# Eight array tiles for an attention's small products, and a new order of one body

## The chip, the core and the metric

One core of one Trainium2 chip runs the kernel. The metric is the device time of one execution in microseconds. The engines are named as the profile names them: PE (TensorE, the 128 x 128 array; PEld is its loading of weights), DVE (VectorE), ACT (ScalarE), POOL (GpSimd) and SP (SyncE, which here only issues transfers). Each runs its own instructions strictly in the order in which the program gives them, and they wait for each other at semaphores.

## What is computed

Eight batches of 256 tokens with 128 features go through one global attention of 16 heads (with a tanh score and bit terms), and then through six layers of local attention and a feed-forward net. Nearly all the time, and all of the change, is in the six layers. Cut to what matters, a layer is:

```python
def attn_layer(x, Wqkv, qs, ksc, Wo):              # 16 heads of 64, windows of 32
    q, k, v = split(x @ Wqkv)
    q, k = rotary(l2norm(q) * qs), rotary(l2norm(k) * ksc)
    # each window of 32 queries sees the 64 keys of its own and the last window
    sim = einsum('bhwie,bhwje->bhwij', q_windows, k_windows) * 8.0
    attn = softmax(where(mask, -max, sim), -1)
    return einsum('bhwij,bhwje->bhwie', attn, v_windows) @ Wo

def ffn_layer(x, g, bln, W1, b1, W2, b2):
    a, gate = split(layernorm(x, g, bln) @ W1 + b1)
    return a * gelu(gate) @ W2 + b2

for i in range(6):
    x = attn_layer(shift_tokens(x), ...) + x
    x = ffn_layer(shift_tokens(x), ...) + x
```

## The kernel before, in words

The global stage (`build_global`) ends after about 345 us and isn't touched. `build_layers` works through 48 pairs of a layer and a batch. They are pipelined over bodies: `step(n, ...)` of each engine is written once and handles four pairs at a time, in four stages. F is the first half of pair n: the raw products for q and k and their norms. A is the attention of pair a = n-1, C the output projection and the mean and variance of pair t = n-2, E the feed-forward net of pair r = n-3. Bodies 3 to 47 hold all four stages (45 of them); bodies 0 to 2 and 48 to 50 hold some. In a body the order of the calls in `step` is the order on that engine; there are five such lists, written by hand or by a program, and semaphores alone tie them together.

What the calls do in one body, with the engine:

- `raw(n, l, u)` on PE (L1275): unit u of eight, 128 tokens by 512 columns of q or k, in three matmuls. Two units are in flight (`rawb[:, u % 2]`). ACT squares it (`square`, L930), DVE multiplies it with the rotation's table (`rotate`, L1114) and sums the squares of two units (`sum_squares`), POOL adds the two parts (`add_turned`). At the body's end DVE takes the roots of all norms (`roots`).
- `apply_norms(a, u)` on POOL multiplies unit u by its norms; `transpose_qk(a, u)` on PE (L1303) turns it with four transpositions into half of the bank pair `wide`, and `copy_qk(a, u)` on ACT (L936) copies that to qT or kT. Unit u needs the copy of unit u-2, which used the same half.
- `scores(a, g)` on PE (L1314), for a group g of four heads: first the mask as one matmul of the full array (identity by `wmask`), then 32 small products (4 heads, 8 windows) of 64 rows by 32 columns, added to the mask in bank `scb[:, g % 2]`. Each becomes two instructions, so a group has 64. The place in the array is `tile_position=(64 * (h % 2), 32 * h)` for head h, four different tiles of the eight that 64 x 32 tiles make.
- `center(a, g)` on DVE (L1143) takes the maximum and subtracts, `probs(a, g)` on ACT (L953) the exponential, `transpose_probs` on PE four transpositions back into `scb`, `copy_pT` on ACT the copy, `weigh_values(a, g)` on PE (L1335) 32 small products with V (64 instructions again, in four tiles: row 64 * (at % 2), column 32 * (u % 4)), `take_o` on DVE (L1151) divides by the sum and frees `wide`.
- `values` (four product units for V, two of them in the next body), `transpose_o`, `copy_oT` (L962), `project_out` for stage C; `align` (ACT, L988) copies x for the layer norm after DVE's `add_attention`; `means`, `variances`.
- Stage E: `spread_root`, `norm_x`, three times `hidden` (PE, two matmuls of 256 columns), `gelu` (ACT, L1000) and `gate` (DVE, L1175), then `ffn_out` (PE) and `add_ffn`. `hidden(r, 2)` needs the bank of `hidden(r, 0)`, so `gate(r, 0)` must be done. ACT has to load the table of Gelu before the first gelu, and that of Exp before the first exponential of a body: two loads a body.

## Time and profile before

| | us |
|---|---|
| median of 3 runs | 2168.49 |
| lowest, highest | 2164.99, 2172.03 |
| the profiled execution | 2160.48 |
| its span, first to last instruction | 2158.7 |
| one body (35.40 us stretch): PE busy | 34.63 |
| same stretch: DVE, ACT, POOL busy | 29.19, 23.05, 21.42 |

The page gives each engine's busy time over the whole span. The windows view gives the same for a stretch, with PE's granted clock (1.00 is full speed). The timeline lists instructions in order of time; equal ones that follow each other are merged, with their count, and in square brackets stands how long the engine was idle before and which instruction ended that. Matmuls are pipelined, so a matmul's duration is longer than the time until the next one starts; times between two starts say how long a piece holds PE.

### The profile page before, as it was taken

How to read it: one execution, taken by the hardware profiler on the slowest of the kernel's cores; microseconds unless marked ns; L12 is line 12 of the kernel's file. 1: busy time of each engine (PE TensorE's matmuls, PEld its weight loads, DVE VectorE, ACT ScalarE, POOL GpSimd, SP SyncE). 2: the span in 40 equal slices, each digit the busy share in tenths (PEclk: the TensorE clock that was granted, in tenths of full speed). 3: DMA queues.
4: the chain of work that ended last, by engine and by line, in shares of the span. 5: the costliest groups of instructions: out<-in, count | busy, mean ns of one | idle time of the engine just before them, and what ended most of it. 6: DMA issues, size and time to landing. Idle time of an engine off the chain costs nothing. (4 is left out here: it accounts for less than half of the span.)

```text
span 2158.7 us, 83480 instructions
## 1 busy us (share of the span) xinstructions
PE 1941.3 (90%) x33353; PEld 1546.6 (72%) x33353; DVE 1716.5 (80%) x3079; ACT 1327.9 (62%) x2485; POOL 1112.6 (52%) x1423
## 2 busy tenths in 40 slices
PE   4888860799999999999999999999999999999993
PEld 3555540577877878887788888787878887878872
DVE  6898864777788888787878888888888888888864
ACT  3776651465666666666575766666666666666651
POOL 3000001765667565666565766566665667565630
PEclk8688775899999999999999999999999999999997
DMA  2000001110102110102010111010210101110100
GB/s 65 13 19 29 29 31 43 48 37 19 35 17 70 33 35 17 35 17 73 28 35 17 35 56 46 17 35 20 70 37 26 32 20 33 40 35 17 35 19 20
DMA packets 27859, 72.24 MB, mean 33 GB/s; under 512 B 7139, under 2 KB 12686, under 8 KB 27022
## 3 DMA queue, kind: packets, MB, share of 16 engines
q1 hardware_dynamic: 25726, 70.29, 10.9%
q10 hardware_dynamic: 2064, 1.05, 0.2%
q8 instruction: 40, 0.66, 0.1%
q14 instruction: 29, 0.24, 0.0%
HBM read 21.22 MB, written 5.37 MB: 12 GB/s over the span
## 5 line engine op out<-in xcount | busy, mean ns | idle before, releaser
L1122 DVE TENSOR_TENSOR cs<-rawb,rots 128x1024 f32<-128x1024 f32 x384 | 463.9, 1218 | 147.9 <-ACT sq L934 141.6
L870 POOL TENSOR_TENSOR part<-cs 128x256 f32<-128x256 f32 x384 | 283.0, 737 | 484.7 <-DVE cs L1122 481.4
L879 POOL TENSOR_TENSOR part<-part,nrm 128x512 f32<-128x512 f32 x384 | 392.5, 1049 | 29.6 <-DVE nrm L106 29.3
L934 ACT ACTIVATE sq<-rawb 128x512 f32<-128x512 f32 x384 | 229.0, 596 | 197.8 <-PE rawb L1287 191.6
L871 POOL TENSOR_TENSOR part<-cs 128x256 f32<-128x256 f32 x384 | 280.8, 731 | 0.0
L1311 PE MATMUL wide<-idf,part 128*128 128x128 f32 x1536 | 225.8, 275 | 5.3 <-POOL part L879 2.7
L955 ACT ACTIVATE pr<-pr 128x512 f32<-128x512 f32 x192 | 121.2, 631 | 175.2 <-DVE pr L1148 175.1
L1345 PEld LDWEIGHTS wide<-V,pT 64*32 64x32 f32 x12288 | 187.4, 106 | 56.6 <-issue 56.6
L1126 DVE TENSOR_REDUCE nrm<-sq 128x16 f32<-128x1024 f32 x192 | 227.9, 1207 | 0.0
L1285 PE MATMUL rawb<-wh,xh 128*128 128x512 f32 x384 | 186.2, 485 | 43.8 <-POOL xl L854 28.6
L1345 PE MATMUL wide<-V,pT 64*32 64x65 f32 x12288 | 215.2, 218 | 9.5 <-issue 5.0
L1325 PEld LDWEIGHTS scb<-kT,qT 64*32 64x32 f32 x12288 | 180.0, 107 | 59.0 <-issue 59.0
L1325 PE MATMUL scb<-kT,qT 64*32 64x64 f32 x12288 | 211.3, 218 | 1.7 <-issue 1.7
L1311 PEld LDWEIGHTS wide<-idf,part 128*128 128x128 f32 x1536 | 180.9, 141 | 33.7 <-POOL part L879 6.0
L1147 DVE TENSOR_REDUCE mx<-scb 128x8 f32<-128x512 f32 x192 | 132.7, 691 | 79.3 <-PE scb L1325 79.1
L1366 PE MATMUL tb<-OT,wo 128*128 128x256 f32 x768 | 181.3, 379 | 0.0
L950 ACT ACTIVATE V<-scb 128x512 f32<-128x512 f32 x192 | 115.0, 599 | 95.2 <-PE scb L1301 95.1
L1366 PEld LDWEIGHTS tb<-OT,wo 128*128 128x128 f32 x768 | 141.9, 190 | 19.1
L1287 PE MATMUL rawb<-wh,xl 128*128 128x512 f32 x384 | 152.6, 397 | 0.0
L1286 PE MATMUL rawb<-wl,xh 128*128 128x512 f32 x384 | 151.9, 396 | 0.0
L960 ACT ACTIVATE pT<-scb 128x512 f32<-128x512 f32 x192 | 115.1, 599 | 59.1 <-PE scb L1332 59.1
L1157 DVE TENSOR_TENSOR O<-wide,rden 128x512 f32<-128x512 f32 x192 | 132.7, 691 | 6.7 <-DVE rden L1156 0.2
(211 smaller groups left out, 3975.9 us busy)
## 6 DMA issues: line engine op xcount, KB each, us to landing
V<-V SPq DMA_DIRECT2D x96, 390.0 KB, 4.0
stage<-w_qkv_dram SPq DMA_DIRECT2D x6, 1536.0 KB, 8.9
V<-V SPq DMA_DIRECT2D x48, 130.0 KB, 3.5
scratch<-g_osb SPq DMA_DIRECT2D x8, 512.0 KB, 2.6
wo<-w_o_dram SPq DMA_DIRECT2D x6, 512.0 KB, 9.4
w<-w_dram SPq DMA_DIRECT2D x6, 384.0 KB, 3.1
w<-w_dram SPq DMA_DIRECT2D x6, 192.0 KB, 2.9
g_oc<-scratch SPq DMA_DIRECT2D x32, 32.0 KB
```

What stands on the lines that cost most here:

```text
L870: nc.gpsimd.tensor_tensor(dst[:, :, 0, :], c[:, :, 0, :], s[:, :, 1, :], ALU.add)
L871: nc.gpsimd.tensor_tensor(dst[:, :, 1, :], c[:, :, 1, :], s[:, :, 0, :], ALU.add).then_inc(added, 1)
L879: nc.gpsimd.tensor_tensor(p3, p3, nrm[:, 2, UH * u:UH * u + UH].unsqueeze(2).to_broadcast([P, UH, HD]), ALU.mult).then_inc(scaled, 1)
L934: nc.scalar.activation(sq[:, u % RING, :], rawb[:, u % 2, :], ACT.Square).then_inc(squared, 1)
L1122: nc.vector.tensor_tensor(dst, src, tab, ALU.mult).then_inc(turned, 1)
L1126: nc.vector.tensor_reduce(nrm[:, 0, UH * u:UH * u + 2 * UH], sq[:, u % RING:u % RING + 2, :].rearrange("p k (h d) -> p (k h) d", d=HD), AX ...
L1285: mm(ps, x_hi, wh[:, cols], start=True, stop=False)
L1287: mm(ps, x_lo, wh[:, cols], start=False, stop=True).then_inc(raw_ready, 1)
L1311: last = nc.tensor.transpose(wide[:, u % 2, P * c:P * c + P], part[:, u, P * c:P * c + P], idf[:])
L1325: last = mm(scb[m0:m0 + WIN, g % 2, KW * at:KW * at + KW], qT[r0:r0 + HD, c, WIN * u:WIN * u + WIN], kT[r0:r0 + HD, c, WIN * u:WIN * u + K ...
L1345: last = mm(wide[q0:q0 + WIN, u // 4, VW * h:VW * h + VW], pT[k0:k0 + KW, g % 2, at // 2, WIN * h:WIN * h + WIN], V[k0:k0 + KW, at // 2, G ...
L1366: last = mm(tb[:, 1, 0:T], wo[:, c, :], OT[:, c, :], start=c == 0, stop=c == QC - 1)
```

## The change

Two things are changed, both in `build_layers`.

The first is the small products. `scores` now takes a pair of groups at once (0 and 1, then 2 and 3). The odd group of a pair uses the other four tiles: head h of group g stands at column 32 * (h ^ g % 2) (`probs_at`). The products of both groups alternate, group by group, for each window. The mask is put in by eight matmuls of 64 x 32 tiles, 512 columns each, instead of two of the full array. `scores(a, 0)` waits for the whole of V's copies instead of one earlier bank. In `weigh_values` the second four windows go to column 32 * (u % 4 ^ 2), so that all eight tiles are used in turn; the rows of O in that half then stand in another order, which `copy_oT` undoes with a reversed view.

The second is the order of the body on all four engines: raw units stand in pairs, FFN's last product (`ffn_out`) stands in the middle of the transpositions of q and k, `hidden(r, 0)` and `hidden(r, 1)` follow each other, a value product stands before the last weighing, and so on. On ACT `align` goes ahead of the copies of q and k, `gelu` 0 and 1 come together, and squares 4 and 5 stand before the first exponential.

The code, cut to its core (`scores` in full, of the lists PE's middle):

```diff
+        def probs_at(g, h):
+            return h ^ g % 2
...
-                nc.scalar.activation(OT[:, c:c + 4, P * i:P * i + P], wide[:, k % 2, :].rearrange("p (c q) -> p c q", c=4),
-                                     ACT.Copy).then_inc(ot_copied, 1)
+                if i == 0:
+                    dst, src = OT[:, c:c + 4, 0:P], wide[:, 0, :].rearrange("p (c q) -> p c q", c=4)
+                else:
+                    dst = OT[:, c:c + 4, P:T].rearrange("p c (a q) -> p c a q", a=2)
+                    src = wide[:, 1, :].rearrange("p (c a q) -> p c a q", c=4, a=2)[:, :, ::-1, :]
+                nc.scalar.activation(dst, src, ACT.Copy).then_inc(ot_copied, 1)
...
-            def scores(a, g):
-                if g in (0, 2):
-                    pe.wait_ge(tq_copied, a * NUN + (NUN // 2 if g == 0 else NUN))
-                if g < 2:
-                    pe.wait_ge(v_copied, a * NV + 3 + g)
+            def score_tile(g, h):
+                return HD * (h % 2), WIN * probs_at(g, h)
+
+            def scores(a, pair):
+                wait_apart(pe, cleared, tq_copied, a * NUN + (NUN // 2 if pair == 0 else NUN))
+                if pair == 0:
+                    wait_apart(pe, cleared, v_copied, a * NV + NV)
                 else:
-                    pe.wait_ge(pt_copied, a * NG + g - 1)
-                mm(scb[:, g % 2, :], idb[:], wmask[:], start=True, stop=False)
+                    wait_apart(pe, cleared, pt_copied, a * NG + 2)
+                groups = (2 * pair, 2 * pair + 1)
+                for g in groups:
+                    for h in range(GN):
+                        r0, m0 = score_tile(g, h)
+                        mm(scb[m0:m0 + WIN, g % 2, :], idb[r0:r0 + HD, r0:r0 + WIN], wmask[r0:r0 + HD, :], start=True, stop=False,
+                           tile_position=(r0, m0))
                 for at, u in enumerate(BLOCKS):
-                    for h in range(GN):
-                        c, r0, m0 = 2 * g + h // 2, HD * (h % 2), WIN * h
-                        last = mm(scb[m0:m0 + WIN, g % 2, KW * at:KW * at + KW], qT[r0:r0 + HD, c, WIN * u:WIN * u + WIN],
-                                  kT[r0:r0 + HD, c, WIN * u:WIN * u + KW], start=False, stop=at == NB32 - 1, tile_position=(r0, m0))
-                last.then_inc(s_ready, 1)
+                    for g in groups:
+                        for h in range(GN):
+                            c, (r0, m0) = 2 * g + h // 2, score_tile(g, h)
+                            last = mm(scb[m0:m0 + WIN, g % 2, KW * at:KW * at + KW], qT[r0:r0 + HD, c, WIN * u:WIN * u + WIN],
+                                      kT[r0:r0 + HD, c, WIN * u:WIN * u + KW], start=False, stop=at == NB32 - 1, tile_position=(r0, m0))
+                        if at == NB32 - 1:
+                            last.then_inc(s_ready, 1)
...
                 for h in range(GN):
+                    p0 = WIN * probs_at(g, h)
                     for at, u in enumerate(BLOCKS):
-                        k0, q0 = KW * (at % 2), WIN * (u % 4)
-                        last = mm(wide[q0:q0 + WIN, u // 4, VW * h:VW * h + VW], pT[k0:k0 + KW, g % 2, at // 2, WIN * h:WIN * h + WIN],
+                        k0, q0 = KW * (at % 2), WIN * (u % 4 ^ 2 * (u // 4))
+                        last = mm(wide[q0:q0 + WIN, u // 4, VW * h:VW * h + VW], pT[k0:k0 + KW, g % 2, at // 2, p0:p0 + WIN],
...
```

PE's list after the change, in one line: values 2, transpose_o 0 and 1, values 3, transpose_o 2, project_out 0, transpose_o 3, raw 0 and 1, project_out 1, spread_root, raw 2 and 3, transpose_qk 0 and 1, hidden 0 and 1, transpose_qk 2 and 3, hidden 2, scores pair 0, transpose_qk 4, raw 4 and 5, transpose_qk 5, ffn_out, transpose_qk 6 and 7, transpose_probs 0 and 1, means, weigh 0, scores pair 1, weigh 1, raw 6 and 7, transpose_probs 2, variances, weigh 2, transpose_probs 3, values 0, weigh 3, values 1. DVE's list: rotate 0 and 1, add_attention, norm_x, sum_squares 0, rotate 2, gate 0, sum_squares 2, rotate 3, gate 1 and 2, center 0 and 1, rotate 4, sum_squares 4, rotate 5, add_ffn, deviate, take_o 0, center 2, take_o 1, center 3, rotate 6, take_o 2, rotate 7, take_o 3, sum_squares 6, roots.

What stands on PE around the first scores of a full body, before (L1399, L1400 are the third hidden unit, L1321 the mask, L1325 the products, L1311 a transposition unit, L1285 a raw unit's start; the rows with REGISTER_ALU only reckon a semaphore's count):

```order
L1399 MATMUL tb<-xn,w 128x256
L1400 MATMUL tb<-xn,w 128x256
L1318 REGISTER_ALU
L1321 MATMUL scb<-wmask,idb 128x512
L1325 MATMUL scb<-kT,qT 32x64 x32
L1304 REGISTER_ALU
L1311 MATMUL wide<-idf,part 128x128 x4
L1318 REGISTER_ALU
L1321 MATMUL scb<-wmask,idb 128x512
L1325 MATMUL scb<-kT,qT 32x64 x32
L735 REGISTER_ALU
L1285 MATMUL rawb<-wh,xh 128x512
```

And at the same place after the change (L1415, L1416 the third hidden unit, L1333 the masks, L1339 the products of a pair):

```order
L1415 MATMUL tb<-xn,w 128x256
L1416 MATMUL tb<-xn,w 128x256
L90 REGISTER_ALU
L1333 MATMUL scb<-wmask,idb 32x512 x8
L1339 MATMUL scb<-kT,qT 32x64 x64
L1309 REGISTER_ALU
L1316 MATMUL wide<-idf,part 128x128 x4
L1285 REGISTER_ALU
L735 REGISTER_ALU
L1290 MATMUL rawb<-wh,xh 128x512
L1291 MATMUL rawb<-wl,xh 128x512
L1292 MATMUL rawb<-wh,xl 128x512
```

Both groups' products now stand in one piece with eight masks ahead, and the transposition that stood between them comes behind, followed by two raw units in place of one.

What stands on ACT ahead of the first exponential of a full body, before (L992 and L993 are `align`, L955 the exponential with its table load, L943 a copy of q or k, L934 a square):

```order
L992 ACTIVATE xf<-X 64x256
L993 ACTIVATE xf<-X 64x256
L954 REGISTER_ALU
L955 ACT_TABLE_LOAD
L955 ACTIVATE pr<-pr 128x512
L938 REGISTER_ALU
L943 ACTIVATE qT<-wide 128x4x128
L931 REGISTER_ALU
L934 ACTIVATE sq<-rawb 128x512
```

And after (L939 a square, L948 a copy of q or k, L960 the exponential):

```order
L939 ACTIVATE sq<-rawb 128x512
L943 REGISTER_ALU
L948 ACTIVATE qT<-wide 128x4x128
L936 REGISTER_ALU
L939 ACTIVATE sq<-rawb 128x512
L959 REGISTER_ALU
L960 ACT_TABLE_LOAD
L960 ACTIVATE pr<-pr 128x512
L943 REGISTER_ALU
L948 ACTIVATE qT<-wide 128x4x128
L959 REGISTER_ALU
L960 ACTIVATE pr<-pr 128x512
```

The squares of raw units 4 and 5, with a copy between them, now stand ahead of the table load and the first exponential; before, one square stood behind them.

On ACT ahead of the first gelu, before (L950 a copy of V, L1005 the gelu):

```order
L934 ACTIVATE sq<-rawb 128x512
L948 REGISTER_ALU
L950 ACTIVATE V<-scb 128x8x64
L938 ISA
L943 ACTIVATE qT<-wide 128x4x128
L938 REGISTER_ALU
L943 ACTIVATE qT<-wide 128x4x128
L1002 ISA
L1003 ISA
L1005 ACT_TABLE_LOAD
L1005 ACTIVATE gl<-tb,fpar 128x256
```

And after (L1002 and L1003 are `align`, L1015 the gelu):

```order
L939 ACTIVATE sq<-rawb 128x512
L1002 ACTIVATE xf<-X 64x256
L1003 ACTIVATE xf<-X 64x256
L943 ISA
L948 ACTIVATE qT<-wide 128x4x128
L936 REGISTER_ALU
L939 ACTIVATE sq<-rawb 128x512
L943 REGISTER_ALU
L948 ACTIVATE qT<-wide 128x4x128
L1012 ISA
L1013 ISA
L1015 ACT_TABLE_LOAD
```

Two squares (of raw units 2 and 3) and `align` now come between the first squares and the load of the Gelu table.

## Rows read from the trace of the kernel before

**Rows 1.** The page, part 1: busy us (share of the span) xinstructions.

```profile
PE 1941.3 (90%) x33353; PEld 1546.6 (72%) x33353; DVE 1716.5 (80%) x3079; ACT 1327.9 (62%) x2485; POOL 1112.6 (52%) x1423
```

**Rows 2.** Windows: stretch, length, busy PE, PEld, DVE, ACT, POOL; granted clock, DMA, GB/s.

```profile
50.00:345.00 295.00, 227.89 (x1558) 146.89 (x1558) 238.71 (x749) 183.17 (x403) 12.40 (x15) 0.74 0.07 23
1291.40:1326.80 35.40, 34.63 (x661) 28.55 (x660) 29.19 (x47) 23.05 (x42) 21.42 (x28) 1.00 0.14 43
2100.00:2110.00 10.00, 7.70 (x105) 6.64 (x101) 3.52 (x14) 2.75 (x6) 0.00 (x0) 1.00 0.02 4
```

**Rows 3.** Timeline of PE, raw units of two bodies: start, duration, instruction, count, idle before.

```profile
1292.48 0.47 PE L1285 MATMUL rawb<-wh,xh 128*128 128x512 f32 x1 [0.51 <-POOL xl L854]
...
1293.94 1.89 PE L1366 MATMUL tb<-OT,wo 128*128 128x256 f32 x8
1295.67 0.60 PE L1311 MATMUL wide<-idf,part 128*128 128x128 f32 x4
1296.10 0.61 PE L1387 MATMUL tb<-dg,ones 128*128 128x128 f32 x4
...
1577.05 0.47 PE L1285 MATMUL rawb<-wh,xh 128*128 128x512 f32 x1 [0.51 <-POOL xl L854]
```

**Rows 4.** Timeline until 1312.36 (products, weight loads) and until 1312.40 (products).

```profile
1312.29 0.26 PE L1325 MATMUL scb<-kT,qT 64*32 64x64 f32 x4
1312.29 0.15 PEld L1325 LDWEIGHTS scb<-kT,qT 64*32 64x32 f32 x8 [0.23 <-issue]
...
1312.29 0.32 PE L1325 MATMUL scb<-kT,qT 64*32 64x64 f32 x8
```

**Rows 5.** Timeline of PE around two groups' scores and one weighing.

```profile
1302.00 0.38 PE L1321 MATMUL scb<-wmask,idb 128*128 128x512 bf16 x1
...
1303.34 0.66 PE L1311 MATMUL wide<-idf,part 128*128 128x128 f32 x4
...
1311.97 0.39 PE L1321 MATMUL scb<-wmask,idb 128*128 128x512 bf16 x1
1312.29 1.10 PE L1325 MATMUL scb<-kT,qT 64*32 64x64 f32 x64
1313.19 1.11 PE L1345 MATMUL wide<-V,pT 64*32 64x65 f32 x64
1314.22 0.39 PE L1321 MATMUL scb<-wmask,idb 128*128 128x512 bf16 x1
```

**Rows 6.** Timeline of PE in the global stage, row tiles and column tiles.

```profile
300.87 0.79 PE L577 MATMUL g_addb<-g_bits_s,g_left 64*128 64x256 f32 x4
...
302.31 0.66 PE L596 MATMUL g_ob<-g_pT,g_val 128*32 128x256 f32 x4
```

**Rows 7.** Timeline of ACT in the first half of that body.

```profile
1297.80 1.28 ACT L1005 ACT_TABLE_LOAD   x1
1299.16 0.47 ACT L1005 ACTIVATE gl<-tb,fpar 128x256 f32<-128x256 f32 x1
1299.60 0.60 ACT L943 ACTIVATE kT<-wide 128x512 f32<-128x512 f32 x1
1300.09 0.59 ACT L934 ACTIVATE sq<-rawb 128x512 f32<-128x512 f32 x1
...
1302.58 0.40 ACT L992 ACTIVATE xf<-X 64x256 f32 x1
...
1305.01 0.63 ACT L955 ACTIVATE pr<-pr 128x512 f32<-128x512 f32 x1 [0.31 <-DVE pr L1148]
1305.55 0.58 ACT L943 ACTIVATE qT<-wide 128x512 f32<-128x512 f32 x1
```

**Rows 8.** Timeline of DVE and PE, last two groups of that body.

```profile
1313.45 0.69 DVE L1147 TENSOR_REDUCE mx<-scb 128x8 f32<-128x512 f32 x1 [0.42 <-PE scb L1325]
...
1315.71 0.69 DVE L1147 TENSOR_REDUCE mx<-scb 128x8 f32<-128x512 f32 x1
...
1319.41 1.11 PE L1345 MATMUL wide<-V,pT 64*32 64x65 f32 x64
```

More of the change, by code:

```diff
@@ L1028, in step @@
                     copy_values(a, 3)
+                if F:
+                    square(n, 2)
+                if C:
+                    align(t, bt)
+                if A:
                     copy_qk(a, 0)
+                if F:
+                    square(n, 3)
+                if A:
                     copy_qk(a, 1)
@@ L1075, in step @@
                     square_dev(t)
+                if F:
+                    square(n, 6)
                 if A:
```

109 lines of the change are left out of this document (44 added, 65 removed).

## The prediction

> **What bounds the kernel now.** I read the page's busy shares first, then one body of the layers, because the share of the span mixes stages. Over the span PE is busy 90%, DVE 80%, ACT 62%, POOL 52% [rows 1]. One body in the middle lasts 35.40 us; in it PE is busy 34.63 us, DVE 29.19, ACT 23.05, POOL 21.42, at a granted clock of 1.00 [rows 2]. So PE's own order is the limit: the next body starts when PE has got through this one. Bodies are regular: from one first raw product at 1292.48 to the one eight bodies later at 1577.05 are 284.57 us, 35.57 us a body [rows 3]. PE waits only briefly, 0.51 us before that first product, for POOL's split of x [rows 3]. There are 45 full bodies; three at the start and three at the end are partial.
>
> **What the eight tiles save on PE.** A group's scores are 64 instructions in 64x32 tiles. Four start together at 1312.29, and no fifth by 1312.36; by 1312.40 there are eight [rows 4]. All 64 take 0.90 us (1312.29 to 1313.19), 0.056 us for each round of four [rows 5]. The round is thus the time of one product in its own tile, and the four starts fill about 0.02 to 0.03 us of it. With all eight tiles in use a round can hold eight: 128 instructions of a pair of groups in 16 rounds, 0.90 us, and the 64 of a weighing in 8 rounds, 0.46 us and some 0.13 at the end, where they take 1.03 now (1313.19 to 1314.22) [rows 5].
>
> Whether eight do run at once, no row shows. It needs two row tiles above one column strip to work together, and four column strips fed from the same rows. In the global stage two 64-row tiles of all 128 columns run as pairs: four such products of 256 columns are through in 0.79 us; and four 32-column tiles that share all 128 rows are through in 0.66 us [rows 6]. In turn, at the 0.216 us that a 256-column instruction of the output projection takes (eight in 1.73 us, 1293.94 to 1295.67 [rows 3]), four would need 0.87 us before the last one's latency. So both halves of the claim have a row, and I take the full gain; the other end is no gain, the rounds of four as now.
>
> The Trainium skill speaks against this change in one place. In [rows 4] eight weight loads have started by 1312.36, two for each of the four tiles, while the first four products are still in flight; four tiles have only two row groups, so these loads overlap products of their own row group. TensorE: Matmul & The Clock Gate, Part 3 (The mechanism), says that a weight load overlaps a matmul in flight only where the row group differs; by it, eight tiles in two row groups would gain nothing, which is rival 2 below with its time. The trace does not bear the rule out for four tiles, so I give it little weight.
>
> The masks: one full-width product stands before each group now; mask and products of a group take 1.34 us alone (1302.00 to 1303.34) and 1.22 beside weighings (1311.97 to 1313.19), 0.32 of it until the products start [rows 5]. The change puts eight mask products in the same eight tiles, once for a pair. Side by side they cost about one mask, 0.25; in turn they would cost eight times that, which I hold unlikely by [rows 6]. A pair then costs 0.25 + 0.90, and some 0.23 for changing tile size at both ends where it stands alone: 1.38 instead of 2 x 1.34; between weighings 1.15 instead of about 2.5. Four weighings save about 0.45 each. In all PE loses 1.3 + 1.4 + 1.8 = 4.5 us of work a body, to about 30.1. DVE has 29.2 busy and about 0.8 of short gaps between dependent steps, so it is as full as PE. If work alone set the time, 45 x 4.5 = 200 us would go.
>
> **What the order gives back.** It won't, because at 30 us no engine covers the waits any more. I walk one body of the new order, from its first raw product (time 0), with durations of before, along the waits that end last.
>
> To the FFN's third hidden unit. PE does two raw units (1.46), half a projection (1.73), the spreading product (four instructions, like a transposition unit's 0.43) and a raw unit (0.73) [rows 3], so ACT gets raw unit 2 at 4.35 + 0.28 of hand-over (0.26 from PE to DVE in [rows 8], rounded up). ACT now has in this order: square 0.49, align 0.83 (two pieces of 0.40), copy 0.48, square 0.49, copy 0.60, and then the load of the Gelu table, 1.28 us [rows 7]. The activation (0.47, 0.1 after the load) ends at 9.37; DVE's gate, of the same size, at 9.92; hidden unit 2 may start at about 10.06. PE, with one more raw unit (0.73), four transposition units (0.43 each) and two hidden units (0.87 each, half of the projection's eight instructions), is there at 8.54. It waits **1.5 us**. Before, the same load is over at 1299.08 and the Gelu starts at 1299.16, while PE has other units to do [rows 7]. Hidden unit 2 ends at 10.93.
>
> To the last transposition unit. Scores pair 1.38, one transposition unit 0.43, two raw units 1.46: raw unit 5 is there at 14.20. ACT squares units 4 and 5 with a copy between them, loads the Exp table (1.30), does the first exponential (0.54), and only then copies unit 5 of q and k (0.60) [rows 7], which transposition unit 7 needs (it writes the same half of the bank). With the square of unit 4 begun before raw unit 5 ends, that is 3.69 after raw unit 5: 17.89. PE's other work there (units 5 and 6 at 0.43, FFN's last product, six 256-column instructions, 1.30) is done 2.16 after it. It waits **1.5 us**. Before, the Exp table is loaded ahead of its exponential, with no square before it that waits for a raw unit.
>
> To the end. Unit 7, two transpositions of probabilities, ACT's copies: weighing 0 starts 1.98 later, 19.87 (a wait of 0.4), takes 0.50; scores pair 1.15; hand-over 0.26 (1313.19 to 1313.45); DVE's center and output of a group 2.26 (1313.45 to 1315.71); from the last center to the last weighing 3.57, where before it is 3.70 (1315.71 on DVE to 1319.41 on PE, 0.13 of it a busy PE) [rows 8]. The last weighing starts at 27.61. From there to the next first raw product it is 1292.48 + 35.57 - 1319.41 = 8.64 now; 0.45 goes with the faster weighing, about 0.75 and 0.4 with the value product and the variances that the new order puts earlier: 7.0. The body lasts **34.6 us**, 0.97 less than 35.57. PE waits about 4.5 of it.
>
> POOL's steps move too, but its 21.4 us leave room: unit 7's norms need unit 3's rotation (about 12 on this clock) and are done about 15, before 17.89. The roots at the body's end are followed by POOL's prepare and norms as now, and PE first needs them 5.1 after the first raw product, when POOL has long begun. The copies of O in another order keep their size (0.6); I cost them at nothing. The new wait of scores for the whole of V costs nothing: that copy ends 3 us after the first raw product, 8 before the scores.
>
> **Sum.** 45 x 0.97 = 44, and about 4 for the scores and weighings of the three partial bodies that have them (they wait for other things too): 48 us. The profiled execution took 2160.48, with a span of 2158.7, and would come to 2112; the median of the three runs is 2168.49, 0.4% more, and the runs lie 7 us apart. From the median I forecast 2121 us. A measurement of this kernel can tell about 0.3% from no change, 6.5 us, that is 2162 to 2175.
>
> **Rivals.**
> 1. The waits are shorter. My walk lets two table loads fall into PE's path, 1.5 us each. If they get out of it by half through slack that I don't see, a body takes 33.1: 45 x 2.47 + 4 = 115, 2053 us. For it: every link is serial, and I added each hand-over. Against: the links are measured. Chance 0.15.
> 2. Slower: the eight tiles run in rounds of four, by the skill's rule or another limit in the array. Four pieces lie on the walked chain: two pairs (0.90 each) and two weighings (0.46 each), 2.72 us. With none of the gain a body takes 37.3, 1.75 more than now, times 45 is 79: 2247 us. It turns the sign from the point where 0.97 of the 2.72 is lost, some 36%. Chance 0.09.
> 3. Half the gain: the starts follow each other at the 7 ns seen in [rows 4], 4 in about 0.026 us, and eight of them just fill a round; if the queue can't keep that pace over 128 instructions, rounds take half as long again. Half of 2.72 is 1.36: 36.0 a body, 0.39 more than now, 2186 us. Chance 0.14.
> 4. A further wait of about 1 us that I did not see, or each hand-over 0.1 longer: no change, 2165. For it: at 30.1 of work on PE and 30 on DVE there is no engine left that hides it. Chance 0.10.
> 5. PE idles enough for a lower clock. In the global stage, with PE busy 77% of the time, the mean granted clock was 0.74; near the end, with 7.70 of 10 us busy, it stayed 1.00 [rows 2]. At 87% I give it 0.04; over 2300 us.
>
> **How the numbers follow.** The forecast has 0.48: 2121, with half a microsecond a body either way 2098 to 2144. Below lies rival 1, above rivals 4, 3, 2 and 5. The range of 8 in 10 leaves out the two slow cases (0.13) and the far side of rival 1: 2047 to 2192. Faster by over 0.3%: 0.47 of the forecast, 0.15, and 0.04 of the others: 0.66. Within 0.3%: 0.01 of the forecast, 0.06 of rival 4 and 0.03 of rival 3: 0.10. Slower: 0.24.
>
> **What would show it.** In the profile after: a pair's 128 instructions in about 0.9 us and eight starts in the first 0.06 us (else rival 2 or 3); a PE gap of over 1 us before the third hidden unit, put down to DVE's gate, and one before the last transposition unit of q and k, put down to ACT's copy (else rival 1); bodies of 34.6 us; clock 1.00 throughout. I am wrong if PE stays as dense as now while bodies get shorter, or if its small products take the time they take today.

## The result, and the profile after

The changed kernel takes 2188.05 us (median of four runs, 2184.59 to 2190.75) beside 2166.74 for the kernel before (2164.24 to 2172.03). The ratio is 1.0094, with a 95% interval of 1.0069 to 1.0119: slower by 0.9%, where I forecast 2121 and faster. The profiled execution took 2188.12 us, with a span of 2186.3.

Page, part 1, of after (busy us, share of the span, instructions), which answers to [rows 1]:

```profile
PE 1815.5 (83%) x33929; PEld 1454.2 (67%) x33929; DVE 1647.0 (75%) x3079; ACT 1312.8 (60%) x2485; POOL 1108.9 (51%) x1423
```

The window of one body of after, from a first raw product to the next (length; busy PE, PEld, DVE, ACT, POOL; granted clock, DMA share, GB/s), which answers to [rows 2]:

```profile
1273.25:1308.86 35.61, 31.92 (x672) 26.49 (x673) 27.74 (x46) 22.61 (x43) 21.42 (x29) 1.00 0.26 85
```

PE did lose work: 31.92 us busy in a body instead of 34.63. But it now stands still for 3.7 us of it, where it stood still for 0.8. The clock is 1.00 in both bodies, so it plays no part in them. The body lasts 35.61 us, as long as before (35.57 on average), and not the 34.6 of my walk.

Timeline of PE in that body of after (start us, duration, instruction, count, idle before and its releaser). L1290 is a raw product, L1415 a hidden unit of FFN, L1333 the masks and L1339 the score products of a pair of groups, L1316 a transposition unit of q and k, L1361 a weighing:

```profile
1273.25 0.47 PE L1290 MATMUL rawb<-wh,xh 128*128 128x512 f32 x1 [0.62 <-POOL xl L859]
...
1283.08 0.70 PE L1415 MATMUL tb<-xn,w 128*128 128x256 f32 x2 [1.13 <-DVE hid L1185]
...
1284.18 0.41 PE L1333 MATMUL scb<-wmask,idb 64*32 64x512 bf16 x8
1284.40 1.46 PE L1339 MATMUL scb<-kT,qT 64*32 64x64 f32 x128
1285.79 0.66 PE L1316 MATMUL wide<-idf,part 128*128 128x128 f32 x4
...
1287.67 0.60 PE L1316 MATMUL wide<-idf,part 128*128 128x128 f32 x4
...
1291.40 0.63 PE L1316 MATMUL wide<-idf,part 128*128 128x128 f32 x4 [1.41 <-ACT qT L948]
...
1293.54 0.85 PE L1361 MATMUL wide<-V,pT 64*32 64x65 f32 x64 [0.21 <-issue]
1294.31 0.41 PE L1333 MATMUL scb<-wmask,idb 64*32 64x512 bf16 x8
1294.52 1.46 PE L1339 MATMUL scb<-kT,qT 64*32 64x64 f32 x128
1295.78 0.86 PE L1361 MATMUL wide<-V,pT 64*32 64x65 f32 x64
...
1301.65 0.85 PE L1361 MATMUL wide<-V,pT 64*32 64x65 f32 x64
...
1308.86 0.47 PE L1290 MATMUL rawb<-wh,xh 128*128 128x512 f32 x1 [0.53 <-POOL xl L859]
```

Two things are to be seen here. Both long waits of my walk are there: 1.13 us before the third hidden unit, put down to DVE's gate, and 1.41 before the last transposition unit, put down to ACT's copy. And the small products are not as short as I took them: from masks to the next instruction, the first pair takes 1.61 us (1284.18 to 1285.79) and the second 1.47 (1294.31 to 1295.78), a weighing 0.77 (1293.54 to 1294.31).

Against my walk, with the body's first raw product as time 0:

| place | walk, us | measured, us | later than walked |
|---|---|---|---|
| third hidden unit starts | 10.06 | 9.83 | -0.23 |
| first pair starts | 10.93 | 10.93 | 0.00 |
| first pair ends | 12.31 | 12.54 | 0.23 |
| raw unit 5 is through | 14.20 | 14.42 | 0.22 |
| last transposition unit starts | 17.89 | 18.15 | 0.26 |
| first weighing starts | 19.87 | 20.29 | 0.42 |
| second pair ends | 21.52 | 22.53 | 1.01 |
| last weighing starts | 27.61 | 28.40 | 0.79 |
| next first raw product | 34.6 | 35.61 | 1.0 |

Up to the first weighing, where the order decides, the walk is right to 0.42 us in 20. The lag comes at three places, and at each of them small products run in eight tiles: 0.23 at the first pair, 0.59 at the first weighing and second pair, and 0.21 from the last weighing to the end. The other differences cancel: the third hidden unit starts 0.23 early and then takes 1.10 us where I had 0.87, 0.2 are lost between raw unit 5 and the first weighing, and 0.22 are made good between the second pair and the last weighing. So it is luck that the first pair starts just where I walked it.

How fast do the eight tiles run? Timeline of PE in after from 1294.5 until 1294.572, 1294.63, 1295.2 and 1295.6; the last number counts the score products that have started by then. The last line is PEld's until 1294.56, and counts the weight loads:

```profile
1294.52 0.25 PE L1339 MATMUL scb<-kT,qT 64*32 64x64 f32 x8
1294.52 0.31 PE L1339 MATMUL scb<-kT,qT 64*32 64x64 f32 x16
1294.52 0.91 PE L1339 MATMUL scb<-kT,qT 64*32 64x64 f32 x71
1294.52 1.30 PE L1339 MATMUL scb<-kT,qT 64*32 64x64 f32 x112
...
1294.52 0.14 PEld L1339 LDWEIGHTS scb<-kT,qT 64*32 64x32 f32 x8
```

Eight have started by 1294.572 and sixteen by 1294.63: these are full rounds of eight, 0.055 us each, as long as a round of four before [rows 4, 5]. So the array does run eight tiles at once, with two row groups only, and eight weight loads have started by 1294.56, while the first products are in flight; rival 2 and the rule behind it, that a weight load overlaps only products of another row group (the Trainium skill, TensorE: Matmul & The Clock Gate, Part 3, The mechanism), don't hold here. But between 1295.2 and 1295.6 only 41 products start, 9.8 ns each, where full rounds would give one every 7. The pace holds for two or three rounds and is then lost. This is what rival 3 said, and the time it gave, 2186 us, is near.

### The profile page after: what moved, and what is told of

It is laid out like the page before. It is cut to its first block and busy times, and to the rows that moved or that the text cites. A ratio compares the mean times of both kernels' runs of the same rounds, so it can differ in the third digit from the quotient of the medians.

```text
span 2186.3 us, 84773 instructions
## 1 busy us (share of the span) xinstructions
PE 1815.5 (83%) x33929; PEld 1454.2 (67%) x33929; DVE 1647.0 (75%) x3079; ACT 1312.8 (60%) x2485; POOL 1108.9 (51%) x1423
## 3 DMA queue, kind: packets, MB, share of 16 engines
q10 hardware_dynamic: 2064, 1.05, 0.2%
## 5 line engine op out<-in xcount | busy, mean ns | idle before, releaser
L939 ACT ACTIVATE sq<-rawb 128x512 f32<-128x512 f32 x384 | 227.4, 592 | 261.9 <-PE rawb L1292 261.7
L1316 PE MATMUL wide<-idf,part 128*128 128x128 f32 x1536 | 219.4, 276 | 68.6 <-ACT qT L948 67.5
L1316 PEld LDWEIGHTS wide<-idf,part 128*128 128x128 f32 x1536 | 177.8, 141 | 106.5 <-issue 77.8
L960 ACT ACTIVATE pr<-pr 128x512 f32<-128x512 f32 x192 | 120.7, 629 | 182.7 <-DVE pr L1156 182.1
L1290 PE MATMUL rawb<-wh,xh 128*128 128x512 f32 x384 | 170.7, 445 | 50.8 <-POOL xl L859 29.7
L1361 PE MATMUL wide<-V,pT 64*32 64x65 f32 x12288 | 167.1, 226 | 38.6 <-issue 35.5
L1361 PEld LDWEIGHTS wide<-V,pT 64*32 64x32 f32 x12288 | 139.9, 106 | 78.8 <-issue 78.6
L978 ACT ACTIVATE OT<-wide 128x512 f32<-128x512 f32 x192 | 109.4, 598 | 101.0 <-PE wide L1372 101.0
L955 ACT ACTIVATE V<-scb 128x512 f32<-128x512 f32 x192 | 114.8, 598 | 73.5 <-PE wide L1361 49.4
L1339 PE MATMUL scb<-kT,qT 64*32 64x64 f32 x12288 | 141.9, 225 | 9.8 <-issue 9.8
L1339 PEld LDWEIGHTS scb<-kT,qT 64*32 64x32 f32 x12288 | 140.4, 105 | 13.9 <-issue 10.6
L1415 PE MATMUL tb<-xn,w 128*128 128x256 f32 x288 | 92.1, 402 | 57.1 <-DVE hid L1185 53.5
```

The lines of the kernel that those rows point to most:

```text
L939: nc.scalar.activation(sq[:, u % RING, :], rawb[:, u % 2, :], ACT.Square).then_inc(squared, 1)
L1290: mm(ps, x_hi, wh[:, cols], start=True, stop=False)
L1316: last = nc.tensor.transpose(wide[:, u % 2, P * c:P * c + P], part[:, u, P * c:P * c + P], idf[:])
L1339: last = mm(scb[m0:m0 + WIN, g % 2, KW * at:KW * at + KW], qT[r0:r0 + HD, c, WIN * u:WIN * u + WIN], kT[r0:r0 + HD, c, WIN * u:WIN * u + K ...
L1361: last = mm(wide[q0:q0 + WIN, u // 4, VW * h:VW * h + VW], pT[k0:k0 + KW, g % 2, at // 2, p0:p0 + WIN], V[k0:k0 + KW, at // 2, GN * g + h, ...
```

## First experiments: the order or the tiles

My theory after the result had two halves. (a) The new order costs PE several microseconds a body, most of it through the two table loads on ACT (one for Gelu, one for Exp) that now stand on PE's path; the eight tiles give a part back. (b) The tiles give only a part because PE's stream of instructions can't be fed faster than about one in 4.15 ns, once what is queued has been used up (an estimate: behind the first rounds, eight products with their eight loads take 0.067 us at the quickest in the trace of after). The rivals: the order is harmless and the tiles are what costs; or the tiles contend in the array or the bank. The first four kernels ran together on one chip; the kernel before took 2162.65 us beside them. By a body's length I mean the mean over 32 bodies in the middle, from the first raw product of one to that of the next: 35.63 us before, 35.98 after. These means hold one long body, the ninth (37.7 us before, 42.0 after); most bodies take 35.5 and 35.7.

**The order alone.** The new order, with scores and weighings back in four tiles and a full-width mask for each group.

```diff
 def probs_at(g, h):
-    return h ^ g % 2
+    return h
 def scores(a, pair):
...
+    for g in (2 * pair, 2 * pair + 1):
+        mm(scb[:, g % 2, :], idb[:], wmask[:], start=True, stop=False)
+        for at, u in enumerate(BLOCKS):
+            for h in range(GN):
+                c, r0, m0 = 2 * g + h // 2, HD * (h % 2), WIN * h
```

> The changed kernel with its new order of the body, but scores and weighings in four tiles and one full-width mask per group, as in the kernel before. Theory (the new order alone costs time, the tiles give part of it back): a pair of groups costs 2 x 1.34 and 2 x 1.22 us again where it now takes 1.60 and 1.47, and two of the weighings on the walked chain 1.03 instead of 0.80; that is 2.5 us a body on top of 35.8, bodies of 37.5 to 38.3 us, 2250 to 2290 us. Rival (the order is harmless, the eight tiles are what costs): bodies of 35.6 us or less, 2167 us or less.

It took 2320.65 us, ratio 1.0719 [1.0662, 1.0777], with bodies of 38.98 us. The order by itself costs 3.35 us a body, 0.7 more than the top of what I expected, and the tiles give 3.0 of it back. The rival falls.

**The tiles alone.** The order of before, with pairs of groups in eight tiles where scores 0 and scores 2 stood.

```diff
                     scores(a, 0)
                     transpose_qk(a, 5, C)
-                    scores(a, 1)
...
                     weigh_values(a, 0)
-                    scores(a, 2)
+                    scores(a, 1)
                     weigh_values(a, 1)
-                    scores(a, 3)
```

> The kernel before with its own order of the body; only the small products go to eight tiles, with the pair of scores at the places where scores 0 and scores 2 stood. Theory (tiles give part of their gain, the order takes it): PE is the bound there, and loses 2.0 us on the pairs and 0.9 on the weighings, 2.9 a body; some of it turns into waits, so bodies of 33.0 to 34.6 us, 2050 to 2125 us. Rival (tiles contend in the array and cost more than they show): bodies of 35.6 us or more, 2167 us or more.

It took 2162.34 us, ratio 1.0003 [0.9978, 1.0028], with bodies of 35.46 us. Neither theory had this: the tiles gain nothing in the old order, though they cost nothing either. Timeline of PE around the second pair (L1342 the pair, L1364 a weighing, L1350 the transposition of a group's probabilities):

```profile
1310.38 1.46 PE L1342 MATMUL scb<-kT,qT 64*32 64x64 f32 x128
1311.64 0.86 PE L1364 MATMUL wide<-V,pT 64*32 64x65 f32 x64
1313.94 0.66 PE L1350 MATMUL scb<-idf,pr 128*128 128x128 f32 x4 [1.44 <-ACT pr L958]
```

That body's window, columns as above:

```profile
1290.63:1325.91 35.28, 32.30 (x672) 26.30 (x673) 29.29 (x47) 22.94 (x42) 21.57 (x28) 1.00 0.15 43
```

The row of all transpositions of probabilities (busy us, mean ns, idle us before them and its releaser):

```profile
L1350 PE MATMUL scb<-idf,pr 128*128 128x128 f32 x768 | 124.8, 285 | 89.9 <-ACT pr L958 89.5
```

PE's work fell from 34.63 to 32.30 us, and waits took its place. A group's way from the end of its scores over DVE and ACT to the transposition of its probabilities takes 2.30 us (1311.64 to 1313.94). Before, PE filled it with a weighing and the scores of the fourth group, 1.03 and some 1.3. Now that group's scores are already in the pair, and PE has only a weighing, 0.86.

**Both table loads early.** The changed kernel with two activations of one column on ACT, each of which makes its table load start while ACT has nothing else to do.

```diff
                     copy_values(a, 3)
+                if E:
+                    nc.scalar.activation(early[:, 0:1], idf[:, 0:1], ACT.Gelu)
...
                     gelu(r, 2)
+                if A:
+                    nc.scalar.activation(early[:, 1:2], idf[:, 0:1], ACT.Exp)
```

> The changed kernel with two activations of a single column added on ACT, one of Gelu after copy_values 3 and one of Exp after the third Gelu, so that both table loads start before the squares and copies that wait for PE. Theory (the two table loads on the path are what PE's two long waits are made of): the wait before the third hidden unit (1.13 us) and the one before the last transposition unit of q and k (1.3 to 1.6 us) shrink by 1 us or more each, bodies of 33.3 to 34.5 us, 2055 to 2115 us. Rival (other waits end at the same time): the loads move, the waits stay with other releasers, bodies of 35.3 us or more, 2165 us or more.

It took 2063.56 us, ratio to before 0.9519 [0.9472, 0.9566], with bodies of 33.29 us. Both waits are gone. All hidden units of FFN and all transposition units of q and k: first the two rows of after, then those of this kernel (the last part is idle time before them, with its releaser):

```profile
L1415 PE MATMUL tb<-xn,w 128*128 128x256 f32 x288 | 92.1, 402 | 57.1 <-DVE hid L1185 53.5 <-DVE xn L1181 3.6
L1316 PE MATMUL wide<-idf,part 128*128 128x128 f32 x1536 | 219.4, 276 | 68.6 <-ACT qT L948 67.5 <-POOL part L884 0.9
```

```profile
L1420 PE MATMUL tb<-xn,w 128*128 128x256 f32 x288 | 92.2, 402 | 3.9 <-DVE xn L1186 3.6 <-DVE hid L1190 0.3
L1321 PE MATMUL wide<-idf,part 128*128 128x128 f32 x1536 | 218.9, 276 | 5.1 <-ACT qT L949 3.1 <-POOL part L885 1.7
```

53.5 and 67.5 us fall to 0.3 and 3.1, 117.6 in all, and the run is 124.5 us shorter than after's (the kernel before took 2166.74 us beside after, 2162.65 beside this one). Why that is enough is seen on ACT: timeline of this kernel around the two loads (L1041 and L1061 are the one-column activations, L940 a square, L1016 the gelu, L961 the exponential):

```profile
1290.62 1.28 ACT L1041 ACT_TABLE_LOAD   x1
1291.92 0.20 ACT L1041 ACTIVATE early<-idf 128x1 f32<-128x1 f32 x1
...
1294.96 0.84 ACT L1016 ACTIVATE gl<-tb,fpar 128x256 f32<-128x256 f32 x2
...
1297.67 1.28 ACT L1061 ACT_TABLE_LOAD   x1
1298.96 0.20 ACT L1061 ACTIVATE early<-idf 128x1 f32<-128x1 f32 x1
1300.18 0.60 ACT L940 ACTIVATE sq<-rawb 128x512 f32<-128x512 f32 x1 [1.01 <-PE rawb L1297]
...
1301.62 0.64 ACT L961 ACTIVATE pr<-pr 128x512 f32<-128x512 f32 x1
```

The Exp load now lies in the time in which ACT waits for PE's raw unit 4, and 1.01 us of that wait are still left behind it.

## What limits eight tiles

Two kernels change the score products alone, with the same bytes loaded as weights or fewer, to tell a stream that is fed too slowly from tiles that contend.

**Half as many products, twice as wide.**

```diff
-for at, u in enumerate(BLOCKS):
+for at in range(4):
...
-    scb[m0:m0 + WIN, g % 2, KW * at:KW * at + KW], qT[r0:r0 + HD, c, WIN * u:WIN * u + WIN],
-    kT[r0:r0 + HD, c, WIN * u:WIN * u + KW]
+    scb[m0:m0 + WIN, g % 2, 2 * KW * at:2 * KW * at + 2 * KW], qT[r0:r0 + HD, c, WIN * at:WIN * at + WIN],
+    kT[r0:r0 + HD, c, WIN * at:WIN * at + 2 * KW]
```

> The changed kernel with half as many score products of twice the width: 64 instructions (32 loads' worth fewer pairs of load and product) of 128 columns for a pair of groups where there are 128 of 64; the same number of columns is streamed, and the scores are not those of the reference. Theory 1 (PE is fed one instruction every 4.15 ns at best once its queue is used up, and this limits eight tiles): half the instructions take about 0.53 us to feed, so the array's own rounds set the time, 8 rounds of about 0.08, and the products of a pair take 0.6 to 0.8 us. Theory 2 (the tiles contend for the array or the bank, by columns streamed): 1.1 us or more, as now (1.26 to 1.39).

Timeline of PE around the second pair:

```profile
1309.16 1.13 PE L1339 MATMUL scb<-kT,qT 64*32 64x128 f32 x64
1310.15 0.85 PE L1361 MATMUL wide<-V,pT 64*32 64x65 f32 x64
...
1309.16 0.91 PE L1339 MATMUL scb<-kT,qT 64*32 64x128 f32 x48
```

The last line counts the products that have started by 1309.80. A pair's products take 0.99 us until the next instruction (1.06 in the first pair), which lies outside both expectations. My round of 0.08 us was too short: eight products have started by 1309.25, sixteen by 1309.36, and 24 by 1309.47, a round each 0.11 us, twice that of 64 columns. The pace holds to the end: 48 products, six rounds, have started by 1309.80, and the last of the 64 starts 0.86 us behind the first. Eight rounds are 0.87, and the pair's 0.99 is that with the wait of the next instruction behind it, where 64-column products take 1.26 to stream the same columns against 0.90 in full rounds. So eight tiles keep full rounds all the way when a round of eight products and eight loads lasts 0.109 us, one instruction every 6.8 ns. That speaks for the stream and against tiles that contend by columns, but by a number that I had not set beforehand, so I put a second kernel beside it.

**As many products, half as wide.**

```diff
-    scb[m0:m0 + WIN, g % 2, KW * at:KW * at + KW]
+    scb[m0:m0 + WIN, g % 2, KW * at:KW * at + KW // 2]
-    kT[r0:r0 + HD, c, WIN * u:WIN * u + KW]
+    kT[r0:r0 + HD, c, WIN * u:WIN * u + KW // 2]
```

> The changed kernel with the same 128 score products of a pair of groups and their 128 weight loads, but each product only 32 columns wide in place of 64; the scores are not those of the reference. The products of half as many at twice the width took 0.99 to 1.06 us for a pair, where 8 rounds at the 0.109 us between the first two rounds of eight would be 0.87. Theory 1 (the stream of instructions feeds one per 4.15 ns once the queue is used up): the number of instructions is the same, so a pair takes 1.1 to 1.4 us, as with 64 columns (1.26 to 1.39). Theory 2 (eight tiles contend by the columns they stream): half the columns, 0.6 to 0.75 us.

Timeline of PE around a pair, then the products that have started by 1320.5 and by 1320.9:

```profile
1320.05 1.29 PE L1339 MATMUL scb<-kT,qT 64*32 64x32 f32 x128
1321.18 0.85 PE L1361 MATMUL wide<-V,pT 64*32 64x65 f32 x64
...
1320.05 0.66 PE L1339 MATMUL scb<-kT,qT 64*32 64x32 f32 x53
1320.05 1.05 PE L1339 MATMUL scb<-kT,qT 64*32 64x32 f32 x101
```

Half the columns save almost nothing: 1.14 us (1320.05 to 1321.18) instead of 1.26, and 1.24 instead of 1.39 in the first pair. In the steady stretch 48 products start in 0.40 us, one every 8.33 ns, each with its weight load: 4.17 ns an instruction. Contention by columns falls; behind the first rounds PE is not given its instructions faster than this. A third reading, that the loads alone can't follow each other faster than one in 8.33 ns, has the first round against it: eight loads start within 0.04 us there (1294.52 to 1294.56 in after), one in 5 ns. Over a longer stretch no run parts the loads from the products. With 64 columns the pace is 9.8 ns a product rather than 8.33. A full round allows 7.0, so 1.3 of the 2.8 ns lost is the feed by itself. The other 1.5 come where the stream, already late, also meets a tile that is still busy; I take that from the pauses between starts (behind the first four rounds of after, some eights of starts take 0.067 us, the pace of this run, and others 0.077 to 0.085), and have not tried it by itself. Nor does a run show why the first rounds go faster; that they were already queued is my reading.

The Trainium skill has a figure for this: TensorE: Matmul & The Clock Gate, Part 3 (Measured speedup vs the span model) gives about 4 ns for each further tile as the cost of issue. Within one round the trace agrees: eight products start within 0.04 us, 5 ns apart. Over a longer stretch it does not: there a tile costs 8.33 ns, 4.17 for each of product and weight load. In before, four tiles with a round of 0.056 us need one instruction every 7 ns, which PE is given; eight need one every 3.5, which it is given for two or three rounds only.

## Second round: where the rest is

**One table early.** The changed kernel with the Exp activation alone (the second of the two edits above).

> The changed kernel with the Exp table alone loaded early; the Gelu table stays where it was. Theory (the two waits lie one behind the other on PE's path, each with its own load): the wait before the last transposition units goes (1.6 us), the one before the third hidden unit stays at 1.1, bodies of 34.2 to 34.7 us, 2100 to 2125 us. Rival (the waits share slack, so that one alone gives little): bodies of 35.2 us or more, 2150 us or more.

It took 2125.77 us, ratio to before 0.9815 [0.9776, 0.9853] beside 2161.75, with bodies of 34.61: the bodies as expected, the time 0.8 us above the range. Each load costs about half: 1.37 us a body for Exp, another 1.32 for Gelu. The waits lie one behind the other, as I walked them.

**The order with early tables, in four tiles.** The kernel of the order alone with both one-column activations.

> The new order with the small products in four tiles and one mask per group, as in the run of the order alone (bodies of 38.98 us), and both table loads early. Theory (the 3.35 us a body that the order costs are mainly the two loads): 2.5 to 2.9 us a body go, bodies of 36.1 to 36.5 us, 2180 to 2215 us, so the order without the loads would be about as good as the old one. Rival (the order has other costs, which the loads cover in this version): bodies of 37.5 us or more, 2250 us or more.

2192.89 us, ratio 1.015 [1.0109, 1.019], bodies of 36.34 us. The loads are 2.64 of the 3.35 us a body that the new order costs. Without them it is still 0.7 us a body behind the old one, until the eight tiles are added.

**Early tables in the old order.** The kernel before with the two activations, and nothing else.

> The kernel before, with nothing changed but the two activations of one column on ACT that start the table loads early. Theory (in the old order PE has other work while the tables load): no change, bodies of 35.5 to 35.8 us, 2155 to 2175 us. Rival (a table load costs its 1.3 us in any order): bodies shorter by 1 us or more, 2120 us or less.

2158.45 us, ratio 0.9983 [0.9949, 1.0017], bodies of 35.64. A table load of 1.28 us cost nothing in the old order, where PE has other work, and its full length in the new one, where it doesn't. The bodies in one table (us, with the run's time behind):

| | old order | old, tables early | new order | new, tables early |
|---|---|---|---|---|
| four tiles | 35.63 (2162) | 35.64 (2158) | 38.98 (2321) | 36.34 (2193) |
| eight tiles | 35.46 (2162) | not run | 35.98 (2188) | 33.29 (2064) |

The eight tiles are worth 3.0 us a body in the new order, with or without early tables, and 0.2 in the old one.

**Filling the wait of the old order.** If the tiles' gain sits in PE's wait for the third group, raw units put there should bring it out. First both of the last raw units:

```diff
                     weigh_values(a, 1)
-                    transpose_probs(a, 2)
                 if F:
                     raw(n, l, 6)
+                    raw(n, l, 7)
+                if A:
+                    transpose_probs(a, 2)
+                if C:
+                    variances(t, E)
```

> The kernel before with eight tiles in its own order, and on PE both last raw units put ahead of the third transposition of probabilities, where PE waits 1.44 us for ACT's exponential (the variances then stand ahead of the third weighing, the first value product ahead of the fourth). Theory (in the old order the tiles' gain of 2.9 us of work a body turned into waits because PE has nothing left to do while a group goes from scores through DVE and ACT): the wait of 1.44 goes, 0.3 to 0.6 comes back ahead of the third weighing, so bodies of 34.2 to 34.7 us, 2105 to 2130 us. Rival (DVE's row of steps sets the end of the body): the wait moves to a later place, bodies of 35.1 us or more, 2150 us or more.

2365.61 us, ratio 1.0924 [1.0891, 1.0957]. This was a mistake of mine, not an answer. Raw unit 7 writes the half of the bank that unit 5 left, and DVE turns unit 5 only after the centers of the last two groups. Timeline of PE behind the wait:

```profile
1311.47 0.77 PE L1293 MATMUL rawb<-wh,xh 128*128 128x512 f32 x1 [3.23 <-DVE cs L1130]
1312.03 0.63 PE L1294 MATMUL rawb<-wl,xh 128*128 128x512 f32 x1
1312.46 0.63 PE L1295 MATMUL rawb<-wh,xl 128*128 128x512 f32 x1
```

Windows ahead of the wait, behind it, and after that (the granted clock is the third number from the end):

```profile
1304.00:1308.00 4.00, 4.00 (x269) 3.35 (x267) 3.17 (x8) 2.15 (x4) 3.16 (x4) 1.00 0.00 0
1311.40:1317.90 6.50, 6.34 (x82) 5.21 (x82) 1.97 (x3) 2.57 (x5) 1.42 (x2) 0.51 0.00 0
1318.80:1322.00 3.20, 3.20 (x18) 2.44 (x18) 3.17 (x5) 2.07 (x4) 2.05 (x3) 1.00 0.00 0
```

The wait is 3.23 us long, and behind it the granted clock is 0.51, the lower of the two levels: a product of 512 columns takes 0.43 us instead of 0.23. So one long wait was paid for twice.

Then raw unit 6 alone, with unit 7 where it was:

```diff
                     weigh_values(a, 1)
+                if F:
+                    raw(n, l, 6)
+                if A:
                     transpose_probs(a, 2)
+                if C:
+                    variances(t, E)
+                if A:
                     weigh_values(a, 2)
```

> The kernel before with eight tiles in its own order, and only one raw unit (the seventh) put ahead of the third transposition of probabilities; the eighth stays behind it, since the raw bank has two halves and PE would wait there for DVE. The variances stand ahead of the third weighing. Theory (the tiles' gain sits in PE's wait of 1.44 us): 0.78 of the wait is filled, about 0.3 comes back before the third weighing, bodies of 34.8 to 35.1 us, 2130 to 2150 us. Rival (DVE's row of steps ends the body): 35.3 us or more, 2155 us or more.

2172.77 us, ratio 1.0042 [1.0024, 1.006], bodies of 35.64. The rival holds as to the time. Part of it is the ninth body, 42.4 us long with a granted clock of 0.59 from 680 to 690; but most bodies take 35.4 too, against 35.3 with the tiles alone. The idle time before transpositions of probabilities falls from 89.9 to 46.0 us, and 14 us of it come back before the weighings and 8 before the hidden units. Timeline of PE at that place:

```profile
1324.49 0.66 PE L1350 MATMUL scb<-idf,pr 128*128 128x128 f32 x4 [0.48 <-ACT pr L958]
1324.99 0.50 PE L1400 MATMUL tb<-mean,dsq 128*128 128x1 f32 x4
1325.88 0.85 PE L1364 MATMUL wide<-V,pT 64*32 64x65 f32 x64 [0.39 <-issue]
```

PE's idle time falls by 22 us in these three groups, and the run gets no shorter; PE's busy time rises by 31.6 in its place (1825.7 to 1857.3). Part of that, I take it, is the tail of a last product that shows as work ahead of each new wait. Whether DVE's row of steps, as the rival has it, or PE's own is what ends the body there, this run doesn't tell. It stays open why the old order can't use the tiles.

**A version on top of early tables.** Two more waits of PE seemed in reach: 0.70 us before the first raw product, where POOL may overwrite the split x only when the fourth value product has read it, and 0.39 before the third weighing.

```diff
                 if A:
                     values(a, l, 2)
+                    values(a, l, 3)
                 if C:
                     transpose_o(t, 0)
                     transpose_o(t, 1)
-                if A:
-                    values(a, l, 3)
...
                     raw(n, l, 6)
-                    raw(n, l, 7)
                 if A:
                     transpose_probs(a, 2)
+                if F:
+                    raw(n, l, 7)
```

> The changed kernel with both table loads early, and two more pieces moved on PE: the fourth value product right behind the third (POOL may overwrite the split x only when it is done, and PE waits 0.70 us for that split before the next body's first raw product), and the last raw unit between the third transposition of probabilities and the third weighing, where PE waits 0.39 us for ACT's copy. Theory (PE's own order still sets the body): both waits go, bodies of 32.0 to 32.5 us, 2010 to 2040 us. Rival (DVE's row of steps from the scores to the roots sets the body, PE waits somewhere else): bodies of 32.9 us or more, 2055 us or more.

2073.26 us, ratio to before 0.9591 [0.9557, 0.9625], bodies of 33.53: both waits went and others came, as the rival said. PE now waits 23.0 us in all for ACT's exponentials, where it waited for none of them, and 12 for copies of O. There was a cost on DVE as well. The end of the chain of roots on DVE, and POOL beside it, first with early tables alone, then in this kernel:

```profile
1317.41 1.10 DVE L105 SCALAR_TENSOR_TENSOR nrm<-nrm 128x66 f32<-128x66 f32 x3
1318.55 0.23 DVE L106 SCALAR_TENSOR_TENSOR nrm<-nrm 128x66 f32<-128x66 f32 x1
...
1318.58 0.76 POOL L859 TENSOR_TENSOR xl<-X,xh 64x256 fp32r<-64x256 f32 x1 [0.15 <-POOL xh L858]
```

```profile
1316.25 1.36 DVE L105 SCALAR_TENSOR_TENSOR nrm<-nrm 128x66 f32<-128x66 f32 x3
1317.64 0.75 DVE L106 SCALAR_TENSOR_TENSOR nrm<-nrm 128x66 f32<-128x66 f32 x1
...
1316.76 0.77 POOL L859 TENSOR_TENSOR xl<-X,xh 64x256 fp32r<-64x256 f32 x1 [0.15 <-POOL xh L858]
1317.58 0.72 POOL L860 TENSOR_TENSOR xl<-X,xh 64x256 fp32r<-64x256 f32 x1
```

With POOL's subtractions moved under the roots, a step of DVE that takes 0.23 us took 0.75, which is the length of a subtraction. SBUF — State Buffer of the Trainium skill (SBUF: two separate sides) tells of a pair of ports that DVE and POOL share, and that one of them holds for a whole instruction; the trace agrees. How much of the 0.24 us a body that this version loses comes from it, no run shows. The best kernel of this study is the changed one with early tables, though the intervals of the two just overlap: it takes 4.8% less time than before and 5.7% less than the change as it was made (2063.56 and 2188.05).

## Why the prediction was wrong

The sign was wrong, by one term of the sum, and a rival that I gave 0.14 had the mechanism and nearly the time.

- **The step that failed** is "both halves of the claim have a row, and I take the full gain". Those rows [rows 6] show each half of it, and eight tiles are in fact active together. They don't show how many instructions a nanosecond PE can be given: four products of 256 columns in 0.66 or 0.79 us, with their loads, ask for one instruction in 80 to 100 ns. I costed a pair at 1.15 us between weighings and 1.38 alone, and a weighing at 0.50. Measured are 1.47, 1.61 and 0.77. On the walked chain that is 0.23, 0.59 and some 0.2, 1.0 us of a body, or 38% of the 2.72 that I had taken as the gain there; PE's work fell by 2.7 us a body and not by 4.5.
- **What row could have told it.** I had the 7 ns between starts in [rows 4] and used them as a pace that the array sets. In rival 3 I asked the right question, whether the queue keeps that pace over 128 instructions, and left it at 0.14, though no row of before showed more than one instruction every 7 ns over a longer stretch. With a bound from rows, 7 ns for each of 256 instructions, a pair's products take 1.8 us, which is no gain; the measured 1.26 lies between that and the 0.90 of full rounds.
- **The walk of the order was right** for eight tiles: both waits and what ends them, 1.13 and 1.41 us where I walked 1.5 each, and the way to the first weighing to 0.42 us in 20. The early tables show it from the other side, since 2.69 us a body leave with the two loads. Rival 1, that they get out of the path by slack, is not what happened.
- **Mis-sized:** the order costs 3.35 us a body by itself, with the old tiles. Rival 2, the nearest that I walked to it, had 1.75 (37.3 us a body; 38.98 are measured). It left the masks as the change has them, while that run puts a full-width mask before each group again, some 0.4 us more for a pair; the rest is open. Under rival 2 I also wrote that losing some 36% of the gain turns the sign, and rival 3 came out slower in my own sum. The 38% lost lie just there, and I gave the two rivals 0.23 together.
- **That rival 3's time came within 2 us is partly luck.** It had 0.39 us more in each full body and nothing elsewhere; most bodies are only some 0.17 longer. From a gain of 48 us to the measured +27.6 of the spans (2158.7 to 2186.3) are 76. From the first full body's start to the last one's, after takes 13.9 us more (476.0 to 2060.6, before 469.5 to 2040.2): some 7.5 in the regular bodies, the rest in a few long ones. The longest lasts 42.0 us, with two waits of 2.2 and 2.4 that the profile puts down to nothing it shows. For the full bodies I had put down a gain of 44. The remaining 13.7 us come from outside, where I had put down a gain of 4 for the partial bodies: 6.5 ahead of the first full body and 7.2 from the start of the last one on.
- **The range** held the time, 2188 in 2047 to 2192, because it took rival 3 in. From 700 to 2050 us the granted clock stayed at 1.00, so rival 5 did not occur in the regular bodies. Around them it did in small: from the first raw product to the first full body the mean granted clock was 0.88 (0.93 before), and from the last full body's start to the end 0.83 (0.88 before).

## What to carry to other kernels

When products get small enough to run in many tiles, ask first how many instructions per nanosecond they need, weight loads included. Here PE was fed one every 4.17 ns at best behind the first rounds, and eight tiles that asked for one in 3.5 got only some 60% of what they could gain: 1.26 us for a pair's products, where four tiles took 1.80 and full rounds would have taken 0.90. When work is taken off the bounding engine, look for what that work was hiding: the same tiles were worth 0.2 us a body in one order and 3.0 in another. And where an engine switches function tables, a one-column activation in its idle time can move the 1.28 us load off the path; in the new order that was worth 2.7 us a body, in the old one nothing.

## What the runs showed of the hardware

- PE starts eight 64x32 tiles of two row groups, products and weight loads alike, in one round of 0.055 us with 64 columns, but keeps that up for two or three rounds only; then a product with its load starts every 9.8 ns, and every 8.33 with 32 columns, 4.17 an instruction. With 128 columns it keeps all eight rounds of 0.109 us.
- A column costs the same in such a tile as at full width: 64 columns take a round of 0.055 us and 128 columns 0.109, 0.85 ns each, and a 256-column product of the output projection takes 0.216 [rows 3], 0.84 ns a column. The raw products, whose operands the kernel declares as float32r, take 0.23 for 512 columns, about half of that.
- A single PE wait of 3.23 us was followed by 6 us at a granted clock of 0.51; the waits of 1.1 and 1.4 us in every body of after left it at 1.00 (700 to 2050 us).
- A DVE step of 0.23 us grew to 0.75 beside a subtraction of POOL.
